# A three-part kernel on one core: the attention part's front regrouped over banks, engines and queues

## The chip, the core and the metric

The kernel runs on one core of one Trainium2 chip. The metric is the device time of one execution in microseconds (us); a run's time is a little longer than the span, which reaches from the first to the last instruction that the profiler recorded. TensorE does the matrix products and transposes into PSUM (eight banks of 128 partitions x 512 fp32), VectorE (DVE) and ScalarE (ACT) read PSUM, GpSimd (POOL) works on SBUF alone, and SyncE (SP) issues DMAs; GpSimd and ScalarE issue DMAs too. Each engine works through its own list of instructions in order, and engines wait for one another on counting semaphores only.

## The reference, cut to what matters

```python
x = x + _L0_attn_a_ref(_layernorm(x), Wq, bq, Wk, bk, Wv, bv, Wo, bo)   # x: 8 x 512 x 256
x = x + _L0_ffn_ref(_layernorm(x), router_w, router_b, w1, b1, w2, b2)
x = x + _L0_attn_b_ref(_layernorm(x), scale1, ..., w_down)
x = x + _L0_ffn_ref(_layernorm(x), router_w, router_b, w1, b1, w2, b2)
# attn_a, 16 heads of 16 columns:
q, k, v = split_heads(x @ Wq + bq), split_heads(x @ Wk + bk), split_heads(x @ Wv + bv)
scores = einsum('bhqd,bhkd->bhqk', q, k) * scale
sparsity = scores.max(-1) - scores.mean(-1)          # per query
_, top_idx = top_k(sparsity, U)                      # 60% of the queries of each head
attn = softmax(scores of the chosen queries); out = attn @ v, zero for the other queries
return out @ Wo + bo
```

## The kernel before, in words

The program has three parts in one instruction stream per engine: attention with all its heads, the projection, and a long block part (two feed-forward nets and the gated recurrence). The change touches the attention part alone, and of that only what runs before and during the first score stage.

Attention works in units u = 0 to 15: batch b = u // 2, and of its 16 heads the half g = u % 2. One unit needs these tasks on TensorE: X0 and X1 (transposes of the two halves of the normalised input, only once a batch), Q and K (six matmuls each: the products are split into a high and a low fp32r part, three passes for each of two halves c of the inner dimension), mean (three matmuls with the column means of K), V (16 small matmuls), mx (transposes of the row maxima), O0 and O1. All these tasks write one PSUM bank, `misc` (bank 7), one after another; a task starts when the engines that read the one before it have said so (`misc_free`, `xT_ready`, `mean_ready`). Banks 0 to 3 hold two score pairs, banks 4 and 5 the transposed scores, bank 6 is `o_bank`.

The front, before the units, does by hand what a unit does for the next one:

- SP loads x of batch 0, then Wq, Wk, Wo, Wv, the biases and all feed-forward weights (two pieces of w1, two of w2 and the router: `ffn_pieces`, `ffn_raw`).
- VectorE takes the statistics of x (`stats`, `variance`), GpSimd the power -1/2 (`rstd`, line 363) and the four tiles of the normalised input (`xn`, line 368). TensorE transposes X0 and X1, ScalarE copies each out (`x_out`) and makes its high part (`x_high`), VectorE its low part (`x_low`). VectorE also splits Wq and Wk (`split_weight`) and clears buffers.
- Q0 then K0: ScalarE makes the high part (`high`), VectorE the low part and for K the row sums (`low`: `q_lo`, `k_lo`, `ksum`, then `kmean`). `stack_one` then moves hi and lo into the stacked operands with DMAs: 24 from SP for Q (line 267, `q_st`), 24 from GpSimd for K (`k_st`), six for each of four pairs j. GpSimd normalises batch 1 and issues the load of batch 2's input between its clearing of buffers and its stacking of K.
- mean0 and V of unit 0's half, then 21 score steps (`scores`, line 818): a pair of 48-row matmuls into two banks, whose 128 x 1024 result VectorE reduces to a row maximum (`score_max`, line 521). The score steps alternate between two pairs of banks, so step n waits for the maximum of step n - 2. Step 4 j and later need the DMAs of pair j. The second half's Q1, K1 and mean1 are put between score steps (`EARLY`).
- After step 15 VectorE makes minus the maxima, TensorE transposes them (mx), ScalarE copies them (`m_copy`), SP puts them into `q_st`, and the units begin with the first transposed scores (line 832). ScalarE's list has, between its copy of mean1 and `m_copy(0)`, a wait for all feed-forward weights and their five high-part copies (line 716).

Of the kernel before, what the change touches and what calls it, by code (L numbers as in the profile page):

```python
# [12 lines left out]
P = 128  # L13
# [105 lines left out]
def attention(nc, ctx, dram, sb, ps, sem, const):  # L119
# [75 lines left out]
    o_bank, misc = bank[6], bank[7]  # L195

# [74 lines left out]
    def sp(eng):  # L271
        ld = lambda out, in_, s: eng.dma_start(out, in_).then_inc(s, 16)
        ld(x_in[:, :, :], dram["x"][0].rearrange("(t p) c -> p t c", p=P), x_loaded)
        for n, name in enumerate(("Wq", "Wk", "Wo")):
            ld(stage[n], dram[name].rearrange("(c p) n -> p c n", p=P), stage_in[n])
# [3 lines left out]
        for src, _, raw in ffn_pieces:  # L279
            ld(raw, src, ffn_raw)  # L280
        for out, in_ in ((rb_all[:, :], dram["rb"].rearrange("n o -> (o n)").partition_broadcast(P)),
                         (b2_all[:, :], dram["b2"].partition_broadcast(P))):
            ld(out, in_, ffn_small)
# [66 lines left out]
    def pool(eng):  # L350
# [33 lines left out]
        normalise(1, TASKS_FIRST.index("X1"))  # L384
        load_next(1)
# [4 lines left out]
        eng.wait_ge(pool_init, 6)  # L390
# [71 lines left out]
    def dve(eng):  # L462
# [26 lines left out]
        def low(which, w, par, freed):  # L489

            g = par
            bias = (bq, bk)[which]
            first = isinstance(w, int) and w < 2
            eng.wait_ge(hi_ready, 2 * w + (which if first else 1 - which) + 1)
            last = v.scalar_tensor_tensor(qk_lo[par][which][:, :], misc[:, :], bias[:, g:g + 1],
                                          qk_hi[par][which][:, :].bitcast(F32), ALU.add, ALU.subtract)
            if which == 0:
                last.then_inc(misc_free, 1)
                return
            v.tensor_reduce(ksum[:, 0:1], misc[:, :], AX_X, ALU.add).then_inc(misc_free, 1)  # L500
            eng.wait_ge(misc_free, freed)
            link(v.tensor_tensor(ksum[:, 1:2], ksum[:, 0:1], bkL[:, g:g + 1], ALU.add))
            link(v.tensor_scalar(kmean[:, :], head_of[:, :], ksum[:, 1:2], 1.0 / L, ALU.mult, ALU.mult))
            link(v.tensor_copy(kmean_w[0][:, 0:HU], kmean[:, :]))
            v.tensor_tensor(kmean_w[1][:, 0:HU], kmean[:, :], kmean_w[0][:, 0:HU].bitcast(F32),
                            ALU.subtract).then_inc(kmean_ready, 1)

        def values(g, no):

            eng.wait_ge(task_done, no + 1)  # L510
            v.tensor_tensor(vz[g][:, :, :, 0:DH],
                            misc[:, :].rearrange("p (t h d) -> p t h d", t=NT, d=DH),
                            bv_all[:, g * P:(g + 1) * P].rearrange("p (h d) -> p h d", d=DH).unsqueeze(
                                1).to_broadcast([P, NT, HU, DH]), ALU.add).then_inc(misc_free, 1)
# [57 lines left out]
        eng.wait_ge(pool_init, 6)  # L572
# [88 lines left out]
    def act(eng):  # L661
# [4 lines left out]
        def x_out(c, no):  # L666
            eng.wait_ge(task_done, no + 1)
            a.activation(xT[:, c, :], misc[:, :], ACT.Copy).then_inc(xT_ready, 1)
# [6 lines left out]
        def high(which, par, no):  # L675
            bias = (bq, bk)[which]
            eng.wait_ge(task_done, no + 1)
            a.activation(qk_hi[par][which][:, :], misc[:, :], ACT.Identity,
# [27 lines left out]
        for c in range(NC):  # L706
            x_out(c, c)
            x_high(c, c + 1)
        eng.wait_ge(w_ready, 1)
        for w in range(2):  # L710
            high(0, w, TASKS_FIRST.index(f"Q{w}"))
            high(1, w, TASKS_FIRST.index(f"K{w}"))
# [51 lines left out]
    def pe(eng):  # L764
        t_ = nc.tensor

        def x_task(c):
            for t in range(NT):
                last = t_.transpose(misc[:, t * P:(t + 1) * P], xn[:, t, c * P:(c + 1) * P], ident[:, :])
            return last  # L770

        def qk_half(which, g, c):
            w = (w_q, w_k)[which]
            for n, (i, k) in enumerate(PASSES):
                last = t_.matmul(misc[:, :], w[i][:, c, g * P:(g + 1) * P], xT_parts[k][:, c, :],  # L775
# [8 lines left out]
        def v_task(g):  # L784
            for t in range(NT):
                for c in range(NC):
                    last = t_.matmul(misc[:, t * P:(t + 1) * P], xT[:, c, t * P:(t + 1) * P],  # L787
# [1320 lines left out]
```

## Time and profile before

| what | us |
|---|---|
| median of 3 runs | 1630.71 (1629.32 to 1631.18) |
| the profiled execution's own time | 1630.55 |
| its span | 1628.8 |
| first transposed scores of unit 0 begin (end of the front) | 66.35 |

A row of a timeline reads: start, duration, engine (SPq, ACTq, POOLq are DMA issues by that engine; PEld is a weight load), line of the kernel, operation, tile written <- tiles read, shape, how many in a row, and in brackets how long the engine sat idle before and what released it. An operation's time in a row xN is that of all N. The chain of waits follows the last instruction back through what released each step. DMA rows give the time from issue to landing.

### The profile page before, as it was taken

Reading aid. Unit: us, or ns where it says so; the run is one execution under the profiler, and the core shown is the slowest. Engines: PE = TensorE matmul, PEld = TensorE weight load, DVE = VectorE, ACT = ScalarE, POOL = GpSimd, SP = SyncE. Lnnn points to the kernel's source line nnn. Section 1 sums busy time; section 2 is a strip of 40 time slices with the busy share of each in tenths; the row PEclk is TensorE's granted clock in tenths of the full one; section 3 lists DMA queues with packets and bytes.
Section 4 is the critical chain, followed back from the end, with each engine's and each line's share of the span. In section 5 each row is a group of like instructions: output and inputs, shape, how many; then the busy total and the mean of one; then the engine's idle time right before and its main releaser. Section 6 shows DMA issues by size and latency. Waiting matters only on the chain.

```text
span 1628.8 us, 25294 instructions
## 1 busy us (share of the span) xinstructions
PE 1465.2 (90%) x8724; PEld 1042.5 (64%) x8724; DVE 1113.9 (68%) x2180; ACT 663.0 (41%) x924; POOL 552.1 (34%) x697
## 2 busy tenths in 40 slices
PE   4788998999898569999988799999999999999898
PEld 2333443443343158888866588878878787888787
DVE  4787888888877965555548668667585857757632
ACT  1366667666666412322232333334333233432211
POOL 6254634535632012523222332332223233322420
PEclk8699999999999869999999999999999999999999
DMA  5222323323222030011010010101010010100001
GB/s 163 43 54 62 74 45 68 67 49 70 51 52 55 1 133 27 27 46 46 27 35 13 14 26 1 40 1 39 0 39 0 13 26 0 39 0 13 13 1 27
DMA packets 56413, 61.03 MB, mean 37 GB/s; under 512 B 15733, under 2 KB 41637, under 8 KB 56349
## 3 DMA queue, kind: packets, MB, share of 16 engines
q1 hardware_dynamic: 42653, 43.89, 10.3%
q0 software_dynamic: 13408, 16.29, 4.7%
q8 instruction: 39, 0.64, 0.2%
q14 instruction: 25, 0.20, 0.0%
q10 hardware_dynamic: 288, 0.00, 0.0%
HBM read 25.51 MB, written 8.90 MB: 21 GB/s over the span
## 4 chain that ended last, share of the span: by engine, by line
PE 43%; issue 26%; DVE 15%; POOL 9%; ACT 5%; DMA 1%; SPq 0%; DVEq 0%; POOLq 0%; ACTq 0%
PE ps L1840 12%; PE ps L1868 9%; DVE mc L521 4%; PE ps L845 4%; PE ps L818 3%; POOL h L1445 3%; PE ps L832 3%; PE ps L1851 2%; POOL kT L1418 2%; PE ps L787 2%; PE ps L775 2%; ACT pT0a L704 1%; PE ps L1880 1%; DVE race L629 1%; PE ps L1826 1%
## 5 line engine op out<-in xcount | busy, mean ns | idle before, releaser
L521 DVE TENSOR_REDUCE mc<-ps 128x2 f32<-128x1024 f32 x256 | 306.2, 1220 | 41.3 <-PE ps L818 40.9
L1868 PE MATMUL ps<-w_hi,h 128*128 128x256 f32 x1024 | 218.9, 298 | 6.7 <-DVE h L1680 6.7
L267 POOL DMA_DIRECT2D k_st<-k_hi x256 | 124.0, 490 | 241.9 <-PE ps L832 226.3
L1747 ACT ACTIVATE h<-ps 128x512 fp32r<-128x512 f32 x128 | 75.5, 598 | 308.1 <-PE ps L1898 308.0
L1868 PEld LDWEIGHTS ps<-w_hi,h 128*128 128x128 f32 x1024 | 165.3, 188 | 13.3 <-DVE h L1680 11.2
L818 PE MATMUL ps<-k_st,q_st 48*128 48x512 f32 x512 | 133.3, 520 | 38.9 <-DVE mc L521 31.8
L1840 PE MATMUL ps<-xT_b,w_hi 128*128 128x512 f32 x512 | 166.8, 407 | 0.0
L1680 DVE SCALAR_TENSOR_TENSOR h<-ps,h 128x512 fp32r<-128x512 f32 x128 | 87.5, 690 | 111.8 <-ACT h L1747 110.0
L1445 POOL TENSOR_TENSOR h<-hf,h 128x512 fp32r<-128x512 f32 x56 | 72.5, 1294 | 254.5 <-DVE h L1693 254.5
L818 PEld LDWEIGHTS ps<-k_st,q_st 48*128 48x128 f32 x512 | 50.0, 192 | 166.3 <-DVE mc L521 94.7
L1868 PE MATMUL ps<-w_lo,h 128*128 128x256 f32 x512 | 142.9, 279 | 0.0
L832 PE MATMUL ps<-q_st,k_st 64*128 64x512 f32 x512 | 110.9, 430 | 16.2 <-ACT pT0a L704 10.7
L1418 POOL TENSOR_TENSOR kT<-kT,aT 128x128 f32<-128x128 f32 (+6 forms) x56 | 72.0, 1285 | 142.4 <-DVE pr L1607 84.3
L1840 PE MATMUL ps<-xT_b,w_lo 128*128 128x512 f32 x256 | 101.6, 397 | 0.0
L1868 PE MATMUL ps<-w_down_b_hi,h 128*128 128x256 f32 x512 | 99.9, 281 | 0.2 <-POOL h L1445 0.2
L1840 PEld LDWEIGHTS ps<-xT_b,w_hi 128*128 128x128 f32 x512 | 89.2, 189 | 14.9 <-issue 0.8
L1868 PEld LDWEIGHTS ps<-w_lo,h 128*128 128x128 f32 x512 | 96.2, 188 | 3.4 <-issue 0.9
L1840 PE MATMUL ps<-xT_b,w_gate_b_hi 128*128 128x512 f32 x256 | 83.7, 408 | 7.1 <-ACT hf L1769 4.0
L1769 ACT ACTIVATE hf<-ps 128x512 f32<-128x512 f32 x56 | 33.5, 598 | 125.8 <-PE ps L1840 125.7
L1868 PEld LDWEIGHTS ps<-w_down_b_hi,h 128*128 128x128 f32 x512 | 81.9, 188 | 2.9 <-POOL h L1445 0.9
L1840 PE MATMUL ps<-xT_b,w_up_b_hi 128*128 128x512 f32 x256 | 82.1, 402 | 0.9 <-DVE hf L1687 0.9
L704 ACT ACTIVATE pT1b<-ps 128x1024 f32<-128x1024 f32 x64 | 65.6, 1025 | 41.5 <-PE ps L832 41.2
(266 smaller groups left out, 3368.2 us busy)
## 6 DMA issues: line engine op xcount, KB each, us to landing
q_st<-q_hi SPq DMA_DIRECT2D x256, 32.0 KB, 2.2
k_st<-k_hi POOLq DMA_DIRECT2D x256, 32.0 KB, 1.9
q_st<-q_lo SPq DMA_DIRECT2D x128, 32.0 KB, 2.0
k_st<-k_lo POOLq DMA_DIRECT2D x128, 32.0 KB, 2.0
x<-in_x_dram SPq DMA_DIRECT2D x8, 512.0 KB, 4.0
x_dram<-x SPq DMA_DIRECT2D x8, 512.0 KB, 2.9
yn<-x_dram SPq DMA_DIRECT2D x16, 256.0 KB, 4.4
x<-x_dram SPq DMA_DIRECT2D x16, 256.0 KB, 3.8
```

The costliest lines, as they stand in the source:

```text
L267: eng.dma_start((q_st, k_st)[which][par][64 * e + DH * r:64 * e + DH * r + DH, j, :].bitcast(F32), src[(2 * j + e) * DH:(2 * j + e + 1) * ...
L521: v.tensor_reduce(mc[par][:, qt, 2 * HU + j:MC:NPAIR], ps[:, at:at + 2, :], AX_X, ALU.max).then_inc(max_done, 1)
L704: a.activation(pT[p % 2][half][:, :, :], ps[:, at:at + 2, :], ACT.Exp).then_inc(exp_done, 1)
L818: last = t_.matmul(bank[2 * odd + e][:, :], q_st[par][64 * e:64 * e + 3 * DH, j, qt * P:(qt + 1) * P], k_st[par][64 * e:64 * e + 3 * DH, j ...
L832: last = t_.matmul(bank[pair_at(u, half) + e][:, :], k_st[par][64 * e:64 * e + 64, j, kt * P:(kt + 1) * P], q_st[par][64 * e:64 * e + 64, ...
L845: last = t_.matmul(o_bank[at:at + OR, :], vz[g][:, kt, HG * gr + q, :], pT[p % 2][q // 2][:, q % 2, :], start=kt == 0, stop=kt == NT - 1, ...
L1418: g.tensor_tensor(keys, keys, decay, ALU.mult).then_inc(R["kd"], 1)
L1445: g.tensor_tensor(lo[:, :], hf[s][m % 2][:, :], hi[:, :].bitcast(F32), ALU.subtract).then_inc(S["hl"], 1)
L1680: v.scalar_tensor_tensor(lo[:, :], ps[:, RING[s] + m % 2, :], 0.0, hi[:, :].bitcast(F32), ALU.max, ALU.subtract).then_inc(F[s]["hl"], 1)
L1747: a.activation(h[s][m % 2][0][:, :], ps[:, RING[s] + m % 2, :], ACT.Relu).then_inc(F[s]["relu"], 1)
L1840: last = t_.matmul(ps[:, bank, :], ws[a][:, c, m * P:(m + 1) * P], xT[s][k][:, c, :], start=n == 0, stop=close and n == NC * len(PASSES) - 1)
L1868: last = t_.matmul(ps[:, ACC[s] + t // 2, (t % 2) * D:(t % 2 + 1) * D], h[s][m % 2][a][:, t * P:(t + 1) * P], ws[k][:, m, :], start=m == 0 ...
```

## The change

- The first tasks get PSUM banks of their own (`FIRST_BANKS`): X0 in 7, X1 in 6, Q0 in 5, K0 in 4, V in 5. So X1 does not wait for X0's copy, K0 not for `q_lo`, and Q0 starts on half c = 0 as soon as that half is split. Bank 7 is used again by mean0 and all later tasks.
- The first input's normalisation: GpSimd makes two tiles of `xn`, VectorE two. One more power on GpSimd, of constants, is put ahead of the first real one.
- VectorE clears `k_st[0]`, `q_st[0]` and `kmean_w` ahead of the statistics; it splits both weights before the input; it makes the high part of the input too (`x_split`), which ScalarE did.
- GpSimd's clearing of `q_st[1]`, `k_st[1]` and of `vz` waits until both halves of the input are split; its normalisation of batch 1 and the next load come behind the stacking of K.
- SP's loads of Wo and of the feed-forward weights come behind the 24 stacking DMAs of Q0.
- V of unit 0 goes from ahead of score step 0 to behind step 1, its copy with bias (`values`) behind the maximum of step 1, and batch 1's statistics from between `q_lo` and `k_lo` to behind the maximum of step 2.

```diff
+FIRST_BANKS = {"X0": 7, "X1": 6, "Q0": 5, "K0": 4, "mean0": 7, "V": 5, "Q1": 7, "K1": 7, "mean1": 7, "mx": 7}
+    first_bank = {t: bank[k] for t, k in FIRST_BANKS.items()}
...
     def sp(eng):
-        for n, name in enumerate(("Wq", "Wk", "Wo")):
+        for n, name in enumerate(("Wq", "Wk")):
...
-        for src, _, raw in ffn_pieces:
-            ld(raw, src, ffn_raw)
+        def later_weights():
+            ld(stage[2], dram["Wo"].rearrange("(c p) n -> p c n", p=P), stage_in[2])
+            for src, _, raw in ffn_pieces:
+                ld(raw, src, ffn_raw)
...
             for j in range(NPAIR // 2 if w else NPAIR):
                 stack_one(eng, 0, w, j, q_in)
+            if w == 0:
+                later_weights()
...
     def pool(eng):
+        g_.tensor_tensor(rstd[:, :], const["plus_half"][:, 0:NT], minus_half[:, 0:NT], ALU.pow).then_inc(pool_init, 1)
+        eng.wait_ge(pool_init, 4)
         def normalise(n, x_no):
-            for t in range(NT):
+            for t in range(NT // 2 if n == 0 else NT):
         def load_next(n):
+            if n == 0:
+                eng.wait_ge(dve_init, 3)
...
         load_next(0)
+        eng.wait_ge(x_lo_ready, 2)
         g_.memset(q_st[1][:, :, :].bitcast(F32), 0.0)
         g_.memset(k_st[1][:, :, :].bitcast(F32), 1.0)
...
-        normalise(1, TASKS_FIRST.index("X1"))
-        load_next(1)
         eng.wait_ge(dve_init, 2)
         eng.wait_ge(misc_free, 2)
         for j in range(NPAIR):
             stack_one(eng, 1, 0, j, k_in)
-        eng.wait_ge(pool_init, 6)
+        normalise(1, TASKS_FIRST.index("X1"))
+        load_next(1)
+        eng.wait_ge(pool_init, 7)
...
     def dve(eng):
+        def x_split(c):
+            eng.wait_ge(xT_ready, c + 1)
+            v.tensor_copy(xT_hi[:, c, :], xT[:, c, :]).then_inc(x_hi_ready, 1)
+            x_low(c, c + 1)
-        for t in range(NT):
-            last = stats(0, t)
-        variance(last)
         v.memset(k_st[0][:, :, :].bitcast(F32), 1.0).then_inc(dve_init, 1)
-        split_weight(0, w_q, QS)
-        eng.wait_ge(w_in, 16 * 5)
-        v.tensor_scalar(bkL[:, :], bk[:, :], float(L), None, ALU.mult)
-        v.tensor_scalar(bq[:, :], bq[:, :], QS, None, ALU.mult).then_inc(w_ready, 1)
-        x_low(0, 1)
-        x_low(1, 2)
-        split_weight(1, w_k, 1.0).then_inc(w_ready, 1)
         v.memset(q_st[0][:, :, :].bitcast(F32), 0.0).then_inc(dve_init, 1)
         for t in kmean_w:
             last = v.memset(t[:, :].bitcast(F32), 0.0)
         link(last)
+        for t in range(NT):
+            last = stats(0, t)
+        variance(last)
+        eng.wait_ge(rstd_ready, 1)
+        for t in range(NT // 2, NT):
+            last = v.tensor_scalar(xn[:, t, :], x_in[:, t, :], neg_mean[:, t:t + 1], rstd[:, t:t + 1],
+                                   ALU.add, ALU.mult)
+        last.then_inc(dve_init, 1)
+        split_weight(0, w_q, QS)
+        split_weight(1, w_k, 1.0).then_inc(w_ready, 1)
+        x_split(0)
+        eng.wait_ge(w_in, 16 * 5)
+        v.tensor_scalar(bkL[:, :], bk[:, :], float(L), None, ALU.mult)
+        v.tensor_scalar(bq[:, :], bq[:, :], QS, None, ALU.mult).then_inc(w_ready, 1)
+        x_split(1)
         eng.wait_ge(pool_init, 3)
         low(0, 0, 0, 1)
-        for t in range(NT):
-            last = stats(1, t)
-        variance(last)
         low(1, 0, 0, 2)
...
-        values(0, TASKS_FIRST.index("V"))
         for n in range(NMS + AHEAD):
             score_max(n, n % 2, n // NMS, n % NMS)
+            if n == 1:
+                values(0, TASKS_FIRST.index("V"))
+            if n == 2:
+                for t in range(NT):
+                    last = stats(1, t)
+                variance(last)
...
     def act(eng):
         for c in range(NC):
-            x_out(c, c)
-            x_high(c, c + 1)
-        eng.wait_ge(w_ready, 1)
+            x_out(c, c, first_bank[f"X{c}"])
+        eng.wait_ge(w_ready, 2)
...
     def pe(eng):
         eng.wait_ge(xn_ready, 1)
-        x_task(0).then_inc(task_done, 1)
-        eng.wait_ge(xT_ready, 1)
-        x_task(1).then_inc(task_done, 1)
-        eng.wait_ge(xT_ready, 2)
-        eng.wait_ge(x_lo_ready, 2)
+        eng.wait_ge(dve_init, 3)
+        for c in range(NC):
+            x_task(c, first_bank[f"X{c}"]).then_inc(task_done, 1)
         eng.wait_ge(w_ready, 1)
-        qk_task(0, 0).then_inc(task_done, 1)
-        eng.wait_ge(misc_free, 1)
-        eng.wait_ge(w_ready, 2)
-        qk_task(1, 0).then_inc(task_done, 1)
+        for which, t in enumerate(("Q0", "K0")):
+            for c in range(NC):
+                eng.wait_ge(x_lo_ready, c + 1)
+                last = qk_half(which, 0, c, first_bank[t])
+            last.then_inc(task_done, 1)
         eng.wait_ge(misc_free, 2)
         eng.wait_ge(kmean_ready, 1)
         mean_task(0).then_inc(task_done, 1)
-        eng.wait_ge(mean_ready, 1)
-        eng.wait_ge(xT_ready, 2)
-        v_task(0).then_inc(task_done, 1)
         for n in range(NMS + AHEAD):
             scores(n, n % 2, n // NMS, 0, n % NMS)
+            if n == 1:
+                eng.wait_ge(xT_ready, 2)
+                v_task(0, first_bank["V"]).then_inc(task_done, 1)
             if n == EARLY[0]:
                 eng.wait_ge(misc_free, 3)
+                eng.wait_ge(mean_ready, 1)
                 qk_half(0, 1, 0)
```

## Rows read from the trace of the kernel before

**Rows 1.** The chain of waits in order of time: start us, us, what.

```profile
31.84 4.33 DMA k_st<-k_hi
...
45.36 1.14 DVE mc L521
...
63.17 0.60 ACT m_rows L692
...
105.11 1.98 PE ps L787 x16
```

**Rows 2.** Timeline, 0 to 13 us: start us, us, engine, line, operation, tiles, count.

```profile
1.37 0.29 POOL L2038 TENSOR_SCALAR_AFFINE_SELECT ident<-ident 128x128 f32<-128x128 f32 x1 [0.24 <-POOL tiny L2036]
...
4.39 2.05 SPq L272 DMA_DIRECT2D w_raw<-in_w_dram  x4
4.99 1.41 DVE L472 BATCH_NORM_STATS2 stat<-x_in 128x6 f32<-128x256 f32 x4 [4.99 <-DMA x_in<-in_x_dram]
...
6.48 2.63 SPq L272 DMA_DIRECT2D rw_raw<-in_rw_dram  x1
...
7.11 0.17 DVE L481 TENSOR_SCALAR ve<-mv 128x4 f32<-128x4 f32 x1
7.37 3.24 POOL L363 TENSOR_TENSOR rstd<-ve,minus_half 128x4 f32<-128x4 f32 x1 [5.13 <-DVE ve L481]
7.65 1.76 DVE L552 MEMSET k_st<- 128x2048 f32 x1 [0.37 <-issue]
...
9.33 0.36 DVE L545 TENSOR_SCALAR wq_a<-oa 128x512 fp32r<-128x512 f32 x1
...
10.71 2.17 POOL L368 TENSOR_SCALAR xn<-x_in,neg_mean,rstd 128x256 f32<-128x256 f32 x4
```

**Rows 3.** Timeline, 13 to 35 us.

```profile
13.03 1.09 PE L769 MATMUL ps<-ident,xn 128*128 128x128 f32 x4 [13.03 <-POOL xn L368]
...
14.81 1.12 PE L769 MATMUL ps<-ident,xn 128*128 128x128 f32 x4 [0.69 <-ACT xT L668]
...
17.25 0.69 DVE L486 TENSOR_TENSOR xT_lo<-xT,xT_hi 128x512 fp32r<-128x512 f32 x1 [1.11 <-ACT xT_hi L673]
...
21.88 0.75 DVE L495 SCALAR_TENSOR_TENSOR q_lo<-ps,bq,q_hi 128x512 fp32r<-128x512 f32 x1 [0.45 <-ACT q_hi L678]
22.55 1.39 DVE L472 BATCH_NORM_STATS2 stat<-x_in 128x6 f32<-128x256 f32 x4
...
22.72 2.54 SPq L267 DMA_DIRECT2D q_st<-q_hi  x4
...
24.56 0.63 PE L775 MATMUL ps<-xT_lo,wk_a 128*128 128x512 f32 x1
...
24.91 1.04 POOL L363 TENSOR_TENSOR rstd<-ve,minus_half 128x4 f32<-128x4 f32 x1 [6.98 <-DVE ve L481]
24.98 0.63 PE L775 MATMUL ps<-xT_hi,wk_a 128*128 128x512 f32 x1
...
27.04 0.68 DVE L500 TENSOR_REDUCE ksum<-ps 128x1 f32<-128x512 f32 x1
...
29.39 1.03 POOL L267 DMA_DIRECT2D k_st<-k_hi  x2
...
30.91 3.78 PE L787 MATMUL ps<-wv_a,xT 128*128 128x128 f32 x16 [0.68 <-ACT mean L685]
```

**Rows 4.** Timeline, the score stage, 37 to 60 us.

```profile
37.14 3.49 DVE L521 TENSOR_REDUCE mc<-ps 128x2 f32<-128x1024 f32 x3 [1.64 <-PE ps L818]
...
55.34 3.88 ACT L716 ACTIVATE w_hi<-w_raw 128x1024 fp32r<-128x1024 f32 x4
```

**Rows 5.** TensorE in stretches of 2 us: busy (count), granted clock, DMA share, GB/s.

```profile
72.00:74.00 2.00, 2.00 (x13) 0.63 0.25 53
```

**Rows 6.** The stacking DMAs (line 267), 0 to 60 us: issue to landing.

```profile
DMA to landing us min/median/max: 1.7/2.0/5.2
```

**Rows 7.** DMA issues, 0 to 36 us: KB each, median us to landing.

```profile
rw_raw<-in_rw_dram SPq DMA_DIRECT2D x1, 16.0 KB, 9.2
```

More of the change, by code:

```diff
@@ L278, in sp @@
         ld(bo_all[:, :], dram["bo"].partition_broadcast(P), w_in)
-        for src, _, raw in ffn_pieces:
-            ld(raw, src, ffn_raw)
-        for out, in_ in ((rb_all[:, :], dram["rb"].rearrange("n o -> (o n)").partition_broadcast(P)),
-                         (b2_all[:, :], dram["b2"].partition_broadcast(P))):
-            ld(out, in_, ffn_small)
+        def later_weights():
+            ld(stage[2], dram["Wo"].rearrange("(c p) n -> p c n", p=P), stage_in[2])
+            for src, _, raw in ffn_pieces:
+                ld(raw, src, ffn_raw)
+            for out, in_ in ((rb_all[:, :], dram["rb"].rearrange("n o -> (o n)").partition_broadcast(P)),
+                             (b2_all[:, :], dram["b2"].partition_broadcast(P))):
+                ld(out, in_, ffn_small)
         def m_rows(w, par):
@@ L494, in low @@
             eng.wait_ge(hi_ready, 2 * w + (which if first else 1 - which) + 1)
-            last = v.scalar_tensor_tensor(qk_lo[par][which][:, :], misc[:, :], bias[:, g:g + 1],
+            src = first_bank[f"{'QK'[which]}{w}"] if first else misc
+            last = v.scalar_tensor_tensor(qk_lo[par][which][:, :], src[:, :], bias[:, g:g + 1],
                                           qk_hi[par][which][:, :].bitcast(F32), ALU.add, ALU.subtract)
@@ L499, in low @@
                 return
-            v.tensor_reduce(ksum[:, 0:1], misc[:, :], AX_X, ALU.add).then_inc(misc_free, 1)
+            v.tensor_reduce(ksum[:, 0:1], src[:, :], AX_X, ALU.add).then_inc(misc_free, 1)
             eng.wait_ge(misc_free, freed)
@@ L510, in values @@
             eng.wait_ge(task_done, no + 1)
+            src = first_bank["V"] if isinstance(no, int) and no == TASKS_FIRST.index("V") else misc
             v.tensor_tensor(vz[g][:, :, :, 0:DH],
-                            misc[:, :].rearrange("p (t h d) -> p t h d", t=NT, d=DH),
+                            src[:, :].rearrange("p (t h d) -> p t h d", t=NT, d=DH),
                             bv_all[:, g * P:(g + 1) * P].rearrange("p (h d) -> p h d", d=DH).unsqueeze(
@@ L571, in dve @@
         v.memset(race[:, 0:PADS], BIG)
-        eng.wait_ge(pool_init, 6)
-        values(0, TASKS_FIRST.index("V"))
+        eng.wait_ge(pool_init, 7)
         for n in range(NMS + AHEAD):
             score_max(n, n % 2, n // NMS, n % NMS)
+            if n == 1:
[4 more added lines that the diff above has]
+                variance(last)
             if n == EARLY[0] + 2:
@@ L664, in act, with x_out @@
         a.dma_start(bk[:, :], dram["bk"]).then_inc(w_in, 16)
-        def x_out(c, no):
+        def x_out(c, no, src=misc):
             eng.wait_ge(task_done, no + 1)
-            a.activation(xT[:, c, :], misc[:, :], ACT.Copy).then_inc(xT_ready, 1)
+            a.activation(xT[:, c, :], src[:, :], ACT.Copy).then_inc(xT_ready, 1)
         def x_high(c, n):
@@ L673, in x_high, with high @@
             a.activation(xT_hi[:, c, :], xT[:, c, :], ACT.Copy).then_inc(x_hi_ready, 1)
-        def high(which, par, no):
+        def high(which, par, no, src=misc):
             bias = (bq, bk)[which]
             eng.wait_ge(task_done, no + 1)
-            a.activation(qk_hi[par][which][:, :], misc[:, :], ACT.Identity,
+            a.activation(qk_hi[par][which][:, :], src[:, :], ACT.Identity,
                          bias=bias[:, par:par + 1]).then_inc(hi_ready, 1)
@@ L706, in act @@
         for c in range(NC):
-            x_out(c, c)
-            x_high(c, c + 1)
-        eng.wait_ge(w_ready, 1)
+            x_out(c, c, first_bank[f"X{c}"])
+        eng.wait_ge(w_ready, 2)
         for w in range(2):
-            high(0, w, TASKS_FIRST.index(f"Q{w}"))
-            high(1, w, TASKS_FIRST.index(f"K{w}"))
+            high(0, w, TASKS_FIRST.index(f"Q{w}"), first_bank[f"Q{w}"])
+            high(1, w, TASKS_FIRST.index(f"K{w}"), first_bank[f"K{w}"])
             mean_copy(w, TASKS_FIRST.index(f"mean{w}"), 0)
@@ L765, in pe, with x_task, qk_half @@
         t_ = nc.tensor
-        def x_task(c):
+        def x_task(c, out=misc):
             for t in range(NT):
-                last = t_.transpose(misc[:, t * P:(t + 1) * P], xn[:, t, c * P:(c + 1) * P], ident[:, :])
+                last = t_.transpose(out[:, t * P:(t + 1) * P], xn[:, t, c * P:(c + 1) * P], ident[:, :])
             return last
-        def qk_half(which, g, c):
+        def qk_half(which, g, c, out=misc):
             w = (w_q, w_k)[which]
             for n, (i, k) in enumerate(PASSES):
-                last = t_.matmul(misc[:, :], w[i][:, c, g * P:(g + 1) * P], xT_parts[k][:, c, :],
+                last = t_.matmul(out[:, :], w[i][:, c, g * P:(g + 1) * P], xT_parts[k][:, c, :],
                                  start=c == 0 and n == 0, stop=c == NC - 1 and n == len(PASSES) - 1)
@@ L782, in qk_task, with v_task @@
             return last
-        def v_task(g):
+        def v_task(g, out=misc):
             for t in range(NT):
                 for c in range(NC):
-                    last = t_.matmul(misc[:, t * P:(t + 1) * P], xT[:, c, t * P:(t + 1) * P],
+                    last = t_.matmul(out[:, t * P:(t + 1) * P], xT[:, c, t * P:(t + 1) * P],
                                      w_v[:, c, g * P:(g + 1) * P], start=c == 0, stop=c == NC - 1)
```

## The prediction

> **What bounds the kernel now.** I read the chain of waits first, from the start to the first units. Up to the first scores it is one chain with nothing beside it: input, statistics, power, normalised tiles, X0, X1, Q0, K0, row sums of K, stacking DMAs of K, score step 0; then it alternates between the maxima on VectorE and the scores on TensorE, and leaves the front through ScalarE's copy of the transposed maxima at 63.17 [rows 1]. The program's later parts follow this copy by waits on one another, none on a time of its own, so I count a microsecond saved ahead of it as one off the run, unless the clock of TensorE says otherwise (below). Then the timelines, for what each step waits on. In the first, see that GpSimd's first power takes 3.24 us and the second, in the next group, 1.04 [rows 2, 3]. In the second, see that X1 waits for X0's copy, that K0 starts behind `q_lo`, and that the sums of K end at 27.72 but GpSimd issues K's first DMA at 29.39, because it is at the next batch's normalisation and load [rows 3]. The sixth DMA, issued at 31.84, took 4.33 to land, against a median of 2.0 for all of these DMAs: the next batch's 512 KB had gone out just ahead of it [rows 1, 6]. V ran in the shadow of that landing, 30.91 to 34.69 [rows 3].
>
> **Start to X0.** VectorE's list begins when the identity is made, at 1.66. It now clears two buffers first, 1.76 each, and two small ones (0.3, an estimate from the same time per element): to 5.5. Before, the statistics began at 4.99, when x landed, and ended with the variance at 7.28, 2.29 later [rows 2]. Now: 5.5 + 2.29 = 7.8, a loss of 0.5. The power then takes 1.04 in place of 3.24: 7.9 to 8.95. Bounds: 1.04 if the first was dear for being first or for VectorE's work beside it; both causes are taken away, as VectorE now waits for the power and the early power went before. GpSimd has two tiles of 0.54 (2.17 / 4), to 10.15 from 9.05; VectorE's two tiles cost between 0.17 (128 x 4) and 0.36 (128 x 512) each, I take 0.3. If the two engines work side by side X0 starts at 10.25; if one stands while the other works, 0.6 for the two tiles and 0.36 for the split of Wq behind them come on top: 11.2. I take 10.5 against 13.03 before [rows 2, 3].
>
> The row that asks for care is the first power: its 2.2 us over the second are nearly the 1.76 + 0.36 that VectorE's clear and split took inside its time [rows 2, 3]. That looks as much like GpSimd standing still as like the price of a first call. The Trainium skill, SBUF — State Buffer, section "SBUF: two separate sides", says that VectorE and GpSimd share one pair of ports, locked whole by one instruction, so that the other engine stands. That row agrees; by this rule X0 would start at 11.2 and the sum below would be 0.7 worse.
>
> **X0 to K0.** X0 to its copy took 14.81 - 13.03 = 1.78 [rows 3]: copied at 12.3. X1, in its own bank, follows at 11.6 and is copied at 13.4. VectorE has by then split both weights (0.36 + 0.69 each and hand-offs, from 9.7 or 10.2 to 12.3 at most), so that work, which before lay between Q0 and K0, is hidden by the transposes. High and low part of half 0 on VectorE: 0.36 + 0.69 + 0.1, to 13.45; the biases' scaling 0.3; half 1 to 14.9. ScalarE's high part goes, at no gain: VectorE's takes its place in the chain. Q0 starts at 13.5 on half 0; its three passes last until about 14.9, when half 1 is there. A pass takes 0.42 (24.98 - 24.56), which is 512 columns at the 1.2 GHz level; K0 took 2.98 from the end of `q_lo` to its own end, 25.61 [rows 3]. So Q0 ends at 16.4 and K0, six passes on, at 18.95: 6.65 earlier.
>
> **K0 to score 0.** From K0's end to the end of `ksum`: 27.72 - 25.61 = 2.1, now 21.05. GpSimd's clears, held back until 14.9, take about 4 us (two of 2,048 elements, as VectorE's 1.76, and two small): done by 19, hidden by Q0 and K0; without that cover each would delay the K DMAs by its length. Behind this wait stand only the K DMAs and the next normalisation. First K DMA at 21.15, against 29.39. The sixth goes out 2.45 later (31.84 - 29.39), 23.6, and lands after 2.0 with the 512 KB load now behind it: 25.6, against 36.17. Bounds 1.7 and 4.33; I take the median, since SP's Q DMAs alone are in flight. mean0 (to about 24) is hidden by the landing, and SP's Q DMAs, from 18.1, are ahead of K's. The first maximum began 0.97 behind the landing: 26.6 against 37.14, 10.5 earlier [rows 1, 3, 4, 6].
>
> **Score steps 0 to 5: the part given back.** V no longer lies in the shadow of the landing. It starts behind step 1's pair, at 27.4, and takes 3.78 [rows 3]: 31.2. VectorE is through with two maxima (1.17 each) at 28.95 and then stands, but for `values` (0.7), until step 2's pair is done at 32.05: 3.1 us of idling. Then maximum 2 to 33.25, batch 1's statistics, which before lay free between `q_lo` and `k_lo`, 2.29 to 35.55; maxima 3 and 4 to 37.9; `q_lo` 0.75 to 38.65. Q1's two halves are through by 35.7 and hide. Maximum 5 starts at 38.65; it did at 45.36 [rows 1, 3, 4]. From here both programs have the same order, so the front ends 6.7 earlier.
>
> **Moved behind Q's DMAs: the weights.** SP is at Q0's 24 DMAs from 18.1, 0.635 each (2.54 / 4), to 33.3; then Wo (0.5), four pieces of w1 and w2 (2.05), the router's piece at 35.9, and the two small loads; Q1's DMAs stand behind these, until 39.7, where they could have gone at 38.7; their first users are ten steps later, so this is hidden. The router's piece took 9.2 to land behind the same weights: 45.1 [rows 2, 3, 7]. ScalarE reaches that wait at 55.34 - 6.7 = 48.6, and its copies (3.88 and a small one) must be done for `m_copy` at 63.17 - 6.7 = 56.5 [rows 1, 4]. So the weights may land at 52.4 and cost nothing. Batch 1's normalisation, now at about 36, is needed only by unit 0.
>
> **The sum.** -6.7 by rows at the lower clock. TensorE now has Q0 and K0 for 5.4 us without a break, and scores and V for 5.5. In the trace, 16 matmuls of V took 3.78 at the lower level and 1.98 at the higher one, and the granted clock went from 0.50 to 1.00 (0.63 in the mean of 72 to 74) after some 3 us of V without a break [rows 1, 3, 5]. A rise within K0 is worth up to 1.2 (half of its 2.55), within V up to 1.8. I add 0.3 net of a late landing and of engines in each other's way: 7.0 in all. The profiled execution took 1630.55 (0.16 under the median of the runs): 1623.5.
>
> **Rivals.**
> - The port is locked. For it: the power's 2.2 us. Against it: nothing that I could find, but the tiles are short. X0 starts 0.7 later, and the early power, held behind VectorE's clears to 5.5, could end 0.9 too late if it also costs 3.24: 1624.2 to 1625.1.
> - K's sixth DMA lands as slowly as before, 4.33, because its own queue and not the 512 KB was the cause: 2.3 more, 1625.8.
> - The clock rises in both long stretches: 3.0 less, 1620.8.
> - Little changes: the front's gain is lost to the clock in unit 0. If V there does not bring the clock up as it did at 72 to 74, unit 0 runs on at the lower level; its eight steps hold 64 score matmuls with 0.21 more each, 13 us if all are exposed. Half a unit takes the gain back: about 1630. Against it: the same V follows the same score steps.
> - Slower: the weights land so late that ScalarE's wait becomes the chain. Each microsecond past 52.4 costs one; from 59.1 on the gain is gone, and past 62.4 the kernel is over 0.2% slower: 1634. That would be 26 us after the issue, where it was 9.2.
>
> **Chances.** About 0.2% (3.3 us) is what a measurement can tell from no change. Forecast 0.46, locked port 0.15, slow landing 0.13, clock 0.12: all faster by more, 0.86. Little change 0.09. Slower 0.05. The range takes in slow landing with the locked port's 0.7 and the run spread above (1627.2), and the clock below (1620.3): about 8 in 10.
>
> **What the profile would show.** The first real power at 1.04 us, X0 at 10.2 to 11.2, X1 with no gap behind it; K0's end near 19, the first K DMA near 21 and score 0 near 26; VectorE idle for about 3 us during V; maximum 5 near 38.7; the front's end near 59.6. I am wrong if ScalarE's weight copies come behind mx, if score 0 is later than 28, or if the units after the front take longer than they did.

## The result, and the profile after

The changed kernel took 1625.8 us in the median of 8 runs (1621.14 to 1627.91), against 1632.08 (1623.84 to 1637.2) for the kernel before beside it: a ratio of 0.996, 95% interval 0.9943 to 0.9977. That is 6.3 us in the medians. The forecast was 1623.5; of the 2.3 between, 1.5 is the kernel before, which took 1632.08 here and 1630.55 where the forecast started from, and 0.8 the gain. The same code, timed once more later, gave 1623.9 (6 runs), ratio 0.9945 (0.993 to 0.9961). The profiled execution is the fastest of the eight: it took 1621.14 with a span of 1619.4, 9.4 below the span before; some 3 of these 9.4 are not the front's (last part of "Why").

The chain of waits of the changed kernel, the lines that answer to [rows 1] (start, duration, what):

```profile
25.12 1.96 DMA k_st<-k_hi
...
28.44 3.71 PE ps L814 x16
...
60.23 0.81 PE ps L859 x2
...
99.15 1.98 PE ps L814 x16
```

See the end of the front: 60.23 for 66.35, so 6.12 earlier, against the 6.7 of the prediction's rows. In unit 0 the V of the next half starts at 99.15 for 105.11 [rows 1], still 5.96 earlier: in these two executions, what the front saved was carried on. The K DMA on the chain lands in 1.96, where it took 4.33, and V now stands on the chain, between scores.

The timeline of the changed kernel up to K's DMAs, in the place of [rows 2, 3]:

```profile
2.14 1.76 DVE L570 MEMSET k_st<- 128x2048 f32 x1 [2.14 <-POOL ident L2065]
2.20 1.03 POOL L367 TENSOR_TENSOR rstd<-plus_half,minus_half 128x4 f32<-128x4 f32 x1
...
4.28 1.76 DVE L571 MEMSET q_st<- 128x2048 f32 x1 [0.37 <-issue]
...
6.36 1.40 DVE L485 BATCH_NORM_STATS2 stat<-x_in 128x6 f32<-128x256 f32 x4
...
8.80 1.01 POOL L373 TENSOR_TENSOR rstd<-ve,minus_half 128x4 f32<-128x4 f32 x1 [5.58 <-DVE ve L494]
9.85 0.90 DVE L580 TENSOR_SCALAR xn<-x_in,neg_mean,rstd 128x256 f32<-128x256 f32 x2 [1.20 <-POOL rstd L373]
9.92 1.50 POOL L378 TENSOR_SCALAR xn<-x_in,neg_mean,rstd 128x256 f32<-128x256 f32 x2
...
11.52 1.94 PE L796 MATMUL ps<-ident,xn 128*128 128x128 f32 x8 [11.52 <-POOL xn L378]
...
21.39 0.68 DVE L514 TENSOR_REDUCE ksum<-ps 128x1 f32<-128x512 f32 x1
...
22.68 1.02 POOL L269 DMA_DIRECT2D k_st<-k_hi  x2 [3.29 <-DVE ksum L514]
```

Two things beside the short power (1.01): the statistics start at 6.36, long after x has landed, because VectorE is at its clears; and all eight transposes of X0 and X1 are one group without a gap.

The same view of the score steps and of ScalarE's weight copies, in the place of [rows 4]:

```profile
27.22 1.22 PE L845 MATMUL ps<-k_st,q_st 48*128 48x512 f32 x4 [2.59 <-DMA k_st<-k_hi]
28.12 2.36 DVE L536 TENSOR_REDUCE mc<-ps 128x2 f32<-128x1024 f32 x2 [4.54 <-PE ps L845]
...
32.19 0.69 DVE L526 TENSOR_TENSOR vz<-ps,bv_all 128x512 f32<-128x512 f32 x1 [1.71 <-PE ps L814]
...
34.06 1.39 DVE L485 BATCH_NORM_STATS2 stat<-x_in 128x6 f32<-128x256 f32 x4
...
39.17 3.48 DVE L536 TENSOR_REDUCE mc<-ps 128x2 f32<-128x1024 f32 x3
...
48.73 0.59 ACT L713 ACTIVATE mean<-ps 8x512 f32<-8x512 f32 x1 [5.19 <-PE ps L820]
49.22 3.88 ACT L743 ACTIVATE w_hi<-w_raw 128x1024 fp32r<-128x1024 f32 x4
```

The two entries in brackets at 28.12 and 32.19 are the waits that are left: VectorE waits for K's DMAs, then for V. The weight copies have no bracket: ScalarE went straight from mean to them, the weights were there.

### The profile page after: what moved, and what is told of

The parts are those of the page before. It is cut to its first block, busy times and chain, and to the rows that moved or that the text cites. A ratio compares the mean times of both kernels' runs of the same rounds, so it can differ in the third digit from the quotient of the medians.

```text
span 1619.4 us, 25247 instructions
## 1 busy us (share of the span) xinstructions
PE 1457.8 (90%) x8675; PEld 1039.8 (64%) x8724; DVE 1114.5 (69%) x2184; ACT 661.2 (41%) x922; POOL 548.8 (34%) x696
## 4 chain that ended last, share of the span: by engine, by line
PE 43%; issue 26%; DVE 15%; POOL 9%; ACT 5%; DMA 1%; another core or an unknown queue 0%; SPq 0%; DVEq 0%; POOLq 0%; ACTq 0%
PE ps L1867 12%; PE ps L1895 9%; DVE mc L536 4%; PE ps L872 4%; PE ps L845 3%; POOL h L1472 3%; PE ps L859 3%; PE ps L1878 2%; POOL kT L1445 2%; PE ps L814 2%; PE ps L802 2%; ACT pT0a L732 1%; PE ps L1907 1%; DVE race L657 1%; PE ps L1853 1%
## 5 line engine op out<-in xcount | busy, mean ns | idle before, releaser
L1895 PEld LDWEIGHTS ps<-w_hi,h 128*128 128x128 f32 x1024 | 165.3, 188 | 13.4 <-DVE h L1707 11.2
```

The costliest lines, as they stand in the source:

```text
L1895: last = t_.matmul(ps[:, ACC[s] + t // 2, (t % 2) * D:(t % 2 + 1) * D], h[s][m % 2][a][:, t * P:(t + 1) * P], ws[k][:, m, :], start=m == 0 ...
```

## The experiments

All twelve in one table: start of X0, end of K0, first scores, maximum 5, first transposed scores (the front's end), and the V of the next half in unit 0. Each is an edit of the changed kernel, except "before, with early power", which is an edit of the kernel before, and "changed, again", which is no edit. "One time" is a single run's time, with that of the kernel before beside it. Eight single times of the changed kernel spread over 6.8 us and eight of the kernel before over 13.4, so the verdicts rest on the landmarks, each from one profiled execution.

| kernel | X0 | K0 ends | scores 0 | max 5 | front's end | V in unit 0 | one time (before) |
|---|---|---|---|---|---|---|---|
| before | 13.03 | 25.61 | 36.31 | 45.28 | 66.35 | 105.11 | 1630.55 |
| changed | 11.52 | 19.96 | 27.22 | 39.17 | 60.23 | 99.15 | 1621.14 |
| changed, again | 11.53 | 20.04 | 27.49 | 39.44 | 60.58 | 99.18 | 1623.33 |
| no early power | 11.48 | 19.21 | 26.60 | 38.42 | 59.46 | 100.75 | 1623.12 (1627.45) |
| before, with early power | 12.97 | 25.55 | 36.15 | 44.64 | 66.32 | 107.81 | 1633.46 (1627.45) |
| weights first | 11.54 | 19.29 | 26.70 | 38.52 | 60.07 | 101.06 | 1626.37 (1627.45) |
| norm on one engine | 12.96 | 21.22 | 28.98 | 40.90 | 62.06 | 103.54 | 1628.91 (1627.45) |
| late clear | 10.15 | 17.59 | 25.02 | 36.84 | 58.35 | 100.66 | 1620.99 (1629.71) |
| statistics early | 11.53 | 20.04 | 27.49 | 38.14 | 58.19 | 99.44 | 1621.72 (1629.71) |
| V ahead of mean | 11.52 | 20.04 | 27.47 | 36.82 | 57.99 | 99.41 | 1625.24 (1629.71) |
| one bank | 11.52 | 22.67 | 30.39 | 41.63 | 63.22 | 104.86 | 1628.85 (1629.71) |
| load ahead of K | 11.54 | 19.36 | 29.51 | 41.47 | 62.65 | 104.30 | 1628.44 (1634.17) |
| three moves | 10.14 | 18.50 | 26.12 | 35.48 | 57.08 | 99.14 | see below |
| clear beside power | 10.84 | 18.23 | 25.63 | 37.44 | 58.97 | 101.08 | 1624.89 (1634.17) |

K0's end moves by up to 0.8 between kernels that are alike up to there, because TensorE's clock rises at another point in K0 (last section). Differences of that size are not read as effects.

**No early power.**

```diff
-        g_.tensor_tensor(rstd[:, :], const["plus_half"][:, 0:NT], minus_half[:, 0:NT], ALU.pow).then_inc(pool_init, 1)
-        eng.wait_ge(pool_init, 4)
```

> The changed kernel without the early power of constants. Theory A, the first power of a run is dear by itself: the first real power takes 3.2 us in place of 1.01, X0 begins at 13.7 in place of 11.52, and the first transposed scores of unit 0 begin at 62.4 in place of 60.23. Theory B, the 3.24 us before came from VectorE's clear and weight split beside it: VectorE waits for the power here, so it stays at 1.0 and nothing moves. Theory C, it came from the weight loads in flight: these come after Q0's DMAs here, so it stays at 1.0 too.

```profile
8.74 1.02 POOL L370 TENSOR_TENSOR rstd<-ve,minus_half 128x4 f32<-128x4 f32 x1 [6.51 <-DVE ve L491]
```

The real power is now the first one of the program, and takes 1.02. A first power is not dear; the early one is worth nothing.

**Before, with early power.** The same two lines put into the kernel before, behind its last mask for `head_of`.

> The kernel before with the early power alone. Theory A (first call dear): the real power takes 1.04 in place of 3.24 and X0 begins at 10.9 in place of 13.03. Theory B (VectorE's work beside it) and theory C (loads in flight): the real power still takes 3.2, X0 at 13.0, the first transposed scores at 66.3.

```profile
7.42 3.13 POOL L366 TENSOR_TENSOR rstd<-ve,minus_half 128x4 f32<-128x4 f32 x1 [4.19 <-DVE ve L484]
7.64 1.76 DVE L555 MEMSET k_st<- 128x2048 f32 x1 [0.37 <-issue]
...
9.32 0.36 DVE L548 TENSOR_SCALAR wq_a<-oa 128x512 fp32r<-128x512 f32 x1
```

A second power takes 3.13 where the order of before is kept. So the 3.24 is not the price of a first power; it belongs to what runs beside it in that order. Which part of that company makes it, "clear beside power" below and "The port" take up.

**Weights first.** Wo and the feed-forward weights go back ahead of Q0's DMAs.

```diff
+        later_weights()
         eng.wait_ge(dve_init, 2)
...
-            if w == 0:
-                later_weights()
```

> The changed kernel with the loads of Wo and the feed-forward weights back ahead of Q0's DMAs; the early power stays. My theory: this move by itself is worth nothing on the chain, as x is loaded first and the weights have landed by 18: the first transposed scores at 60.2 within 0.4. Theory C for the power: it is slow again, about 3.2, X0 at 13.7 and the front's end at 62.4. Rival for the move: the weights in flight delay x, Wq, Wk or Wv, and the statistics or Q0 begin later by up to 1 us.

```profile
8.81 1.01 POOL L372 TENSOR_TENSOR rstd<-ve,minus_half 128x4 f32<-128x4 f32 x1 [5.58 <-DVE ve L493]
```

The power took 1.01 with these weights in flight beside it (282 GB/s from 7 to 9 us and 409 from 9 to 11; the changed kernel had 29 and 0 there). From K's first DMA to the first scores it took 4.69 (22.01 to 26.70; the changed kernel 4.54), and the front ended at 60.07. The front's end is the same within 0.2, so no gain or cost of the weights' move shows, and their traffic alone does not slow the power.

**Norm on one engine.** All four tiles of `xn` on GpSimd.

```diff
-            for t in range(NT // 2 if n == 0 else NT):
+            for t in range(NT):
...
-        eng.wait_ge(rstd_ready, 1)
-        for t in range(NT // 2, NT):
-            last = v.tensor_scalar(xn[:, t, :], ...)
-        last.then_inc(dve_init, 1)
```

> The changed kernel with all four tiles of the first normalised input on GpSimd. Theory: VectorE and GpSimd stand in each other's way (two tiles took 1.50 on GpSimd against 1.09 for two of four alone), but the split still pays: four tiles take 2.2 from 9.9, X0 begins at 12.2, the front ends 0.6 later, 60.9. Rival, they work one after another: four tiles on GpSimd alone end no later than both did, 11.4 to 11.6, and the front's end does not move.

```profile
8.57 0.42 DVE L558 TENSOR_SCALAR wq_a<-oa 128x512 fp32r<-128x512 f32 x1
8.80 1.28 POOL L373 TENSOR_TENSOR rstd<-ve,minus_half 128x4 f32<-128x4 f32 x1 [5.57 <-DVE ve L492]
...
10.19 2.62 POOL L378 TENSOR_SCALAR xn<-x_in,neg_mean,rstd 128x256 f32<-128x256 f32 x4
```

X0 starts 1.44 later, and the front ends 1.83 later, against the 0.7 and 0.6 that were expected: the four tiles took 2.62 beside VectorE's split of Wk, not 2.2. VectorE's weight split beside the power stretches it from 1.01 to 1.28 only.

**Late clear.** VectorE's clear of `q_st[0]` goes behind `x_split(1)`; the waits that count VectorE's clears are renumbered to match, which the cut of the diff leaves out.

```diff
-        v.memset(q_st[0][:, :, :].bitcast(F32), 0.0).then_inc(dve_init, 1)
         for t in kmean_w:
...
         x_split(1)
+        v.memset(q_st[0][:, :, :].bitcast(F32), 0.0).then_inc(dve_init, 1)
```

> The changed kernel with the clear of q_st put off from ahead of the statistics to behind both halves' splits, where VectorE idles for 2.75 us. Theory: the statistics began at 6.36 because the clears in front of them ended then, not because x was late, so they begin at 4.7 to 5.0, X0 at 10.2 (11.52 in the changed kernel), K0 ends 1.3 earlier, at 18.6, and the front ends at 58.9. Rival: x or the weights are not there sooner, or the clear is now in the way of q_lo: less than 0.5 gained.

```profile
4.99 1.40 DVE L485 BATCH_NORM_STATS2 stat<-x_in 128x6 f32<-128x256 f32 x4 [0.80 <-DMA x_in<-in_x_dram]
...
14.64 1.76 DVE L589 MEMSET q_st<- 128x2048 f32 x1 [0.37 <-issue]
```

The statistics wait for x again, X0 starts at 10.15: the early clear of `q_st` cost the change 1.37. In the gap before `q_lo` the clear costs nothing. The front ends 1.88 earlier; what goes beyond 1.37 is TensorE's clock, which rose inside K0 here (X0 to K0's end took 7.44, for 8.44).

**Statistics early.** Batch 1's statistics ahead of the score maxima, in the wait for K's DMAs.

```diff
         v.memset(race[:, 0:PADS], BIG)
+        for t in range(NT):
+            last = stats(1, t)
+        variance(last)
...
-            if n == 2:
-                for t in range(NT):
-                    last = stats(1, t)
-                variance(last)
```

> The changed kernel with batch 1's statistics ahead of the first maximum, where VectorE idles for 4.5 us, in place of behind maximum 2. Theory: they are hidden there, and the maxima are paced by VectorE alone: maximum 5 at 37.0 (39.25 in the changed kernel, 2.3 earlier) and the front's end at 58.0. Rival: TensorE, which has Q1's two halves between these steps, becomes the bound, and only 1.0 to 1.5 is gained: maximum 5 at 37.8 to 38.2.

The statistics ran from 23.5 to 25.9 at no cost, with first scores at 27.49; the front ended 2.04 earlier. At maximum 5 it was only 1.03 (39.17 to 38.14), as the rival had it. The rest is gained by maximum 8. In this kernel maxima 5 to 8 follow one another:

```profile
38.14 4.61 DVE L536 TENSOR_REDUCE mc<-ps 128x2 f32<-128x1024 f32 x4
```

In the changed kernel maximum 8 waits for TensorE:

```profile
43.58 1.23 DVE L536 TENSOR_REDUCE mc<-ps 128x2 f32<-128x1024 f32 x1 [0.94 <-PE ps L845]
```

There TensorE runs at the 1.2 GHz level: the last two passes of K1, put between these score steps, start 0.42 apart (41.76 and 42.18), and from the score step ahead of them to the one behind it takes 2.30 (40.44 to 42.74). With the statistics early these passes start 0.22 apart, the 2.4 GHz level, and the same work takes 1.32 (39.42 to 40.74). So 1.0 of the 2.04 is the statistics' new place and 1.0 the clock.

**V ahead of mean.** V of unit 0 between K0 and mean0, where the kernel before had it behind mean0, with `values` ahead of the maxima; the lines behind step 1 go.

```diff
-TASKS_FIRST = ["X0", "X1", "Q0", "K0", "mean0", "V", "Q1", "K1", "mean1", "mx"]
+TASKS_FIRST = ["X0", "X1", "Q0", "K0", "V", "mean0", "Q1", "K1", "mean1", "mx"]
...
+        eng.wait_ge(misc_free, 1)
+        eng.wait_ge(xT_ready, 2)
+        v_task(0, first_bank["V"]).then_inc(task_done, 1)
         eng.wait_ge(misc_free, 2)
```

> The changed kernel with V between K0 and mean0, where TensorE idles for 3.1 us, in place of behind score step 1. Theory: V's place behind step 1 cost VectorE 2.4 us of idling; V from 20.0 to 23.8 and mean0 behind it are hidden by K's DMAs, score 0 stays at 27.2, maximum 2 begins at 30.5 in place of 32.9 and the front ends at 57.8. Rival: mean0, late by 2, holds Q1 up, or the score steps wait for their DMAs: less than 1 gained.

```profile
19.83 2.10 PE L813 MATMUL ps<-wv_a,xT 128*128 128x128 f32 x16
...
28.30 3.49 DVE L536 TENSOR_REDUCE mc<-ps 128x2 f32<-128x1024 f32 x3 [4.10 <-PE ps L844]
```

V fits into the wait for K's sums and DMAs, and it took 2.10 where 3.8 was expected, close to the 1.98 of the higher clock level. Three maxima then follow without a gap, and the front ends 2.24 earlier. V behind step 1 costs the change that much.

**One bank.** The first tasks back into bank 7, with their waits for the task before.

```diff
-FIRST_BANKS = {"X0": 7, "X1": 6, "Q0": 5, "K0": 4, "mean0": 7, "V": 5, ...}
+FIRST_BANKS = {"X0": 7, "X1": 7, "Q0": 7, "K0": 7, "mean0": 7, "V": 7, ...}
...
+            if c:
+                eng.wait_ge(xT_ready, c)
...
+            if which:
+                eng.wait_ge(misc_free, 1)
```

> The changed kernel with all first tasks in bank 7 again, each behind the copies of the one before. Theory: X1 starts 0.7 later, Q0 waits for the second copy (0.4 later), and K0 waits for q_lo: from 17.3 to 19.7, so that K0 ends at 22.6 in place of 19.96 and the front's end is at 62.9. Rival, banks are not what held K0: K0's end moves by less than 1.

```profile
13.30 1.12 PE L796 MATMUL ps<-ident,xn 128*128 128x128 f32 x4 [0.69 <-ACT xT L696]
...
19.74 0.80 PE L802 MATMUL ps<-xT_hi,wk_a 128*128 128x512 f32 x1 [1.71 <-DVE q_lo L509]
```

Both gaps of before are back, and the front ends 2.99 later, at 63.22: the banks are worth 3.0 of the change's 6.1.

**Load ahead of K.** A 512 KB load of `x_tiles` into a buffer that is idle then, from GpSimd just ahead of K's DMAs.

```diff
+        g_.dma_start(pT[0][0][:, :, :].rearrange("p a (b c) -> p (a b) c", c=D),
+                     dram["x_tiles"][:, 0:NT, :]).then_inc(idle_load, 16)
         for j in range(NPAIR):
             stack_one(eng, 1, 0, j, k_in)
```

> The changed kernel with one more load of 512 KB from GpSimd straight ahead of K's DMAs, into a buffer that is not used until the units (ScalarE waits for it there). Theory: the sixth of K's DMAs took 4.33 to land before because such a load was in front of it: here K's DMAs go out 0.8 later and the sixth lands after about 4.3 (1.96 in the changed kernel), score 0 at 30.3 in place of 27.2. Rival, the slow landing came from the queue or from the weights: landing stays at 2.0 to 2.3 and score 0 is at 28.0.

The chain of waits of this kernel:

```profile
22.04 0.78 POOL pT0a L400
22.81 2.44 POOL k_st L270 x5
25.25 4.12 DMA k_st<-k_hi
29.51 1.22 PE ps L849 x4
```

The landing is 4.12, as with the load of before (4.33), and 1.96 without: the load makes the slow landing, the queue without it does not. From K0's end to the first scores it took 10.15, for 7.26 in the changed kernel and 10.70 before: of the 3.44 that the change saved in this stretch, a load ahead of K's DMAs takes 2.9 back, about as much as the banks.

**Three moves.** Late clear, statistics early and V ahead of mean in one kernel, and on the same chip the changed kernel once more, both timed in six executions.

> The changed kernel with the late clear of q_st, V between K0 and mean0, and batch 1's statistics ahead of the first maximum, all three. Theory: they act at different places and add up, 1.4 + 2.2 + 1.0 to 2.0: the front ends at 55 to 56 (60.23 in the changed kernel) and the run is 4 to 5 us faster than the changed kernel, 0.993 to 0.994 of the kernel before. Rival: the DMAs of the later pairs or the weights become the bound and less than 3 is gained.

> The changed kernel itself, timed on the same chip as the one with three moves: 0.996 of the kernel before, front's end at 60 within 0.8.

Three moves: median 1624.43 of 6 runs (1617.22 to 1626.72), ratio to the kernel before 0.9936 (0.9914 to 0.9959). The changed kernel again: 1623.9, 0.9945 (0.993 to 0.9961). The intervals overlap: the front ends 3.15 earlier and the time is not measurably better, where 4 to 5 us were expected. At 57.08 the front's end also falls short of the 55 to 56 expected, so the three do not simply add up: maxima 3 and 4 now wait 0.93 and 1.07 for TensorE's scores. The six times lie apart: four took 1623.09 to 1626.72 with a mean granted clock of 0.960 to 0.963, two took 1617.22 and 1619.31 with 0.969 and 0.967, below the fastest of the changed kernel's 14 times (1621.14). So the same code keeps or loses several us with its clock from one execution to the next. Where the profiled one, of 1623.09, lost them can be read from the chains. Three moves:

```profile
83.71 3.09 DMA q_st<-q_lo
...
86.84 0.80 PE ps L843 x2
...
88.07 1.84 PE ps L870 x8
...
94.17 0.98 PE ps L870 x8
```

The changed kernel:

```profile
86.16 3.41 DMA q_st<-q_lo
...
89.61 0.50 PE ps L845 x2
...
90.34 0.98 PE ps L872 x8
...
94.17 0.99 PE ps L872 x8
```

And the windows of 86 to 94 us for TensorE (length, busy time, granted clock, DMA share, GB/s), three moves first:

```profile
86.00:94.00 8.00, 7.16 (x27) 0.57 0.11 25
```

```profile
86.00:94.00 8.00, 5.07 (x35) 1.00 0.19 44
```

Both wait for Q's DMA (2.6 and 2.9 us of TensorE standing). Behind that wait three moves are 2.77 ahead, but run at the 1.2 GHz level (8 matmuls in 1.84), the changed kernel at 2.4 (0.98). After one group the lead is 1.41, at 94.17 it is nothing.

**Clear beside power.** The clear of `q_st[0]` right behind the variance, as `k_st`'s was before.

```diff
-        v.memset(q_st[0][:, :, :].bitcast(F32), 0.0).then_inc(dve_init, 1)
         for t in kmean_w:
...
         variance(last)
+        v.memset(q_st[0][:, :, :].bitcast(F32), 0.0).then_inc(dve_init, 1)
```

> The changed kernel with the clear of q_st put beside the first real power, as a clear was in the kernel before; VectorE's weight splits stay behind. Theory: this clear is what made the power 3.24: it is 2.7 to 3.2 here, and X0 begins at about 12. Rival, the split did it or both are needed: the power stays at 1.0 to 1.3, VectorE's two tiles wait for the clear's end at 9.4, and X0 begins at 10.6 to 11.

```profile
7.45 1.01 POOL L373 TENSOR_TENSOR rstd<-ve,minus_half 128x4 f32<-128x4 f32 x1 [4.23 <-DVE ve L494]
7.67 1.76 DVE L577 MEMSET q_st<- 128x2048 f32 x1 [0.37 <-issue]
8.57 2.16 POOL L378 TENSOR_SCALAR xn<-x_in,neg_mean,rstd 128x256 f32<-128x256 f32 x2
```

A clear that starts 0.22 into the power leaves it at 1.01, so the theory is refuted. GpSimd's two tiles behind it take 2.16 in place of 1.50. Of these the first, beside the clear, takes 1.34, for 0.68 beside VectorE's tiles in the changed kernel; so the clear does slow GpSimd, but not this power.

## Why the prediction was right, and where its steps were off

**Start to X0** came out at 11.52, not 10.5. Three terms were too small. VectorE began at 2.14, 0.48 behind the identity, and not at 1.66, and it stood 0.37 ahead of the second clear: statistics at 6.36 for 5.5 (late clear: a loss of 1.37, not 0.5). The 0.37 could have been read before: it stands in brackets at 7.65 in [rows 2]. The power was as said, 1.01 for 1.04. The tiles took 1.50 on GpSimd and 0.90 on VectorE, for 1.09 and 0.6. But of the two causes that the prediction named for the dear power, the first call is ruled out (no early power, and before with early power), and VectorE's clear and split are not shown to be the other (next part). That the power came out at 1.01 is in part luck: the change took away whatever it was.

**The port.** From the power's end to X0 it took 1.71, between the prediction's 1.30 for engines side by side and 2.25 for engines that stand for one another. GpSimd's two tiles stretched from 1.09 to 1.50 beside VectorE's tiles and split, and to 2.16 with a clear beside the first, while four alone had 2.17 [rows 2]. The Trainium skill, SBUF — State Buffer, section "SBUF: two separate sides", has whichever starts first hold the shared ports for its whole instruction while the other stands, but on VectorE's side only an instruction in a two-port mode or with two SBUF inputs. The tiles fit that in part. The clears read nothing, and no row shows their mode: the powers of 1.01 and 1.03 beside a clear of 1.76 were not stopped, the tile of 1.34 was slowed. So the prediction's reading of the 3.24, that 2.2 is nearly 1.76 + 0.36 and GpSimd stood still for the clear and the split, is not borne out; the sum agreed by coincidence.

What makes the 3.24 stays open. Weights in flight (1.01, weights first), a split beside it (1.28, norm on one engine) and a clear beside it (1.01, clear beside power) each fail to do it alone. In the order of before the split only starts at 9.33, when a power of 1.01 from 7.37 would long be over, so something must stretch the power before the split can count. A clear with the weights in flight beside it is what before had there (204 GB/s from 7 to 9 us, for 33 in clear beside power), and no run has these two alone.

**X0 to K0** was right: 8.44 (11.52 to 19.96) against 8.45 by the prediction's steps. One bank shows the mechanism: 0.69 ahead of X1 and 1.71 ahead of K0 come back. GpSimd's clears, held back to 15.70, ended at 19.4 and were hidden, as costed.

**K0 to score 0.** The sums of K took the 2.1, but GpSimd's first DMA went out 0.62 behind them, where I had 0.1: the term was short by 0.5. The trace of before has it, in the second half of the heads: the sums end at 52.17, GpSimd's first DMA starts at 52.72. Landing 1.96 for 2.0. The rival "K's sixth DMA lands as slowly" is refuted by the load ahead of K: the 512 KB was the cause.

**Score steps.** From maximum 0 to maximum 5 the changed kernel took 11.05 (28.12 to 39.17), where I had 12.05 (26.6 to 38.65). VectorE's gap at V was 1.71 + 0.69 for `values` = 2.4 in place of 3.1, with the statistics as costed: V began 0.25 behind maximum 0, where I had 0.8. So this step paid back 1.0 of the 1.5 lost before. V ahead of mean (2.24) and statistics early (1.03 of its 2.04) show that "the part given back" was real.

**The weights** were hidden as said; the rival "slower" did not come near: the router's piece went out at 37.09 and landed after 6.6, and there is no wait at 49.22.

**The sum.** Front 6.12 by the trace, 6.7 by the rows of the prediction; the medians differ by 6.3. Errors of both signs, of up to 1.0 each, nearly cancelled, and that is luck; the order of the waits was as said. The 0.3 for a rise of the clock was not seen: Q0's and K0's passes start 0.43 apart, the lower level, up to the last one, and in V the clock stayed low (3.71). It rose behind V, Q1's passes being 0.24 apart from 33.47 on, where VectorE paces the steps.

**The rest of the profiled 9.4.** Matched instruction by instruction on ScalarE, the changed run is 5.7 to 6.4 ahead from 49 to 836 us, then 7.8, then 9.0. The two steps lie where the profiled run of before was at a low clock: windows of before (length, busy time of PE, PEld, DVE, ACT, POOL, granted clock, DMA share, GB/s),

```profile
836.00:846.00 10.00, 7.08 (x19) 5.63 (x20) 1.71 (x3) 2.65 (x4) 0.71 (x1) 0.66 0.02 5
912.00:918.00 6.00, 5.19 (x18) 4.06 (x18) 4.08 (x9) 1.99 (x3) 3.01 (x3) 0.72 0.00 0
```

and of the changed kernel over the same work, as the counts show:

```profile
829.60:838.20 8.60, 5.71 (x19) 4.59 (x20) 1.68 (x3) 2.65 (x4) 0.71 (x1) 0.80 0.02 4
904.20:909.00 4.80, 3.93 (x18) 2.95 (x18) 4.28 (x9) 2.03 (x3) 2.62 (x3) 1.00 0.01 2
```

The code there is the same in both, so these 3 us are the clock's and not the front's. They are not a chance of one execution either: matched in the same way, the changed kernel's second profiled execution has both steps (6.0, 7.4, 8.6), the kernel before with early power and the three moves have neither. What ties them to a kernel is not shown. The rival "the front's gain is lost to the clock in unit 0" did not happen to the change in its two profiled executions, but it did to the three moves in theirs: the loss is there, behind the wait for Q's DMA and not in V, where I had put it.

## What to carry to other kernels

Give tasks that follow one another in a start-up chain their own PSUM banks: here that was 3.0 of the 6.1 us. Cheap work goes where its engine waits anyway (the clear behind the input's split, worth 1.4 us; statistics and V in the wait for K's sums and DMAs, worth 1.0 and 2.2), and a large load behind the small DMAs that the chain waits for, not ahead of them (a landing of 1.96 in place of 4.12). A front's gain is only had if it is still there after the first long wait of TensorE: look at a landmark behind that wait, in more than one execution, before trusting a few us.

## What the hardware showed that I had not expected

- The three moves' loss in unit 0 is no single case. In the table every edit of the changed kernel has lost ground at unit 0's V against the changed kernel: late clear is 1.88 ahead at the front's end and 1.51 behind at V, statistics early 2.04 ahead and then 0.29 behind, one bank 2.99 behind and then 5.71. Each of them has a granted clock under 1.00 between 70 and 105 us (0.88 to 0.95); the two profiled executions of the changed kernel have 1.00 there. It need not be the edit: before with early power, whose front ends as that of before (66.32), is 2.70 behind before at V, at 0.86 between 70 and 105 us for 0.95. In the three moves the fall comes behind TensorE's wait for Q's DMA (2.60), yet the changed kernel stood 2.92 in one execution and 2.56 in the other and kept its clock in both. Each edit was profiled once. What decides it stays open.
- The clock rises inside K0 at points that differ between kernels with the same instructions there: in the changed kernel the passes are 0.43 apart to the last, with weights first 0.23 from the tenth on, and K0 ended 0.7 earlier. The windows' clock column says 1.00 for 12 to 19 us, where the passes' spacing is that of the lower level. The two do not agree there, and this text goes by the spacing.
- VectorE stood 0.37 or 0.38 ahead of each clear of 128 x 2048 that did not open its list, in every run and whatever ran before it, and GpSimd took 0.55 to 0.62 from the end of K's sums to its first DMA.
